# Three of the four dense experts of the untyped attention's mixture moved into its score loop

## The edit

Three experts are cut into 72 slices, one for each round of the score loop (each expert 6 units of four tiles, each unit four slices: two of the first layer, two of the second; the 25th tile goes with the last unit). Each engine does its part of a slice inside its step of the round. The answers go to DRAM. While the gates are computed they are read back with the last expert's weights. Behind the gates the fourth expert runs alone, and VectorE adds the three stored answers times their gates. The score loop of this stage is written out instead of rolled. The rest of the second list is sent beside the typed attention's weights (60 columns) and sums (126), the type order is written beside the softmax sums, and some buffers change place. The core of the diff:

```diff
+    def place(self, n):
+        unit, part = n // self.STEPS, n % self.STEPS
+        e, u = unit // self.units, unit % self.units
+        return e, u, part, u == self.units - 1
+
...
+    def store(self, sp, n):
+        if not 0 <= n < self.slices:
+            return
+        e, u, part, last = self.place(n)
+        if part == 2 and u == 0 and e and e + 1 < self.experts:
+            self.load(sp, e + 1)
+        if part >= 2:
+            done = self.tiles_before(n)
+            for k in range(3 if last and part == 3 else 2):
+                t = u * 4 + 2 * (part - 2) + k
+                sp.wait_ge(self.answered, done + k + 1)
+                sp.dma_start(self.answers[e, t * P:(t + 1) * P, :], self.y[:, (done + k) % self.RING, :]
+                             ).then_inc(self.stored[(done + k) % self.RING], 16)
+
...
+    def multiply(self, pe, n):
+        if not 0 <= n < self.slices:
+            return
+        nc, fc = self.nc, self.fc
+        e, u, part, last = self.place(n)
+        q, mids, tiles = e % 2, self.mids_before(n), self.tiles_before(n)
+        if part < 2:
+            if u == 0 and part == 0:
+                pe.wait_ge(self.loaded[q], 32 * (e // 2 + 1))
+            for b in range(2):
+                f = 2 * part + b
+                if part:
+                    pe.wait_ge(self.read, mids + b - 1)
+                elif tiles:
+
+                    pe.wait_ge(self.answered, tiles if u == 0 or b else tiles - 2)
+                for k in range(2):
+                    mm = nc.tensor.matmul(self.ps[b][:], self.wm[q][:, k, f * P:(f + 1) * P],
+                                          self.xt[:, k, u * self.WIDE:(u + 1) * self.WIDE], start=(k == 0), stop=(k == 1))
+                mm.then_inc(self.multiplied, 1)
+            return
+        b = part - 2
+        if part == 2:
+            pe.wait_ge(self.read, mids)
+        elif last:
+            pe.wait_ge(self.read, mids)
+        for k2 in range(2):
+            at = (2 * b + k2) * P
+            for k in range(fc):
+                mm = nc.tensor.matmul(self.ps[b][:, k2 * D:(k2 + 1) * D], self.h[:, k, at:at + P], self.wl[q][:, k, :],
+                                      start=(k == 0), stop=(k == fc - 1))
+            mm.then_inc(self.finished, 1)
+        if last and part == 2:
+            for f in range(fc):
+                for k in range(2):
+                    mm = nc.tensor.matmul(self.ps[1][:, f * P:(f + 1) * P], self.wm[q][:, k, f * P:(f + 1) * P],
+                                          self.xt[:, k, (NT - 1) * P:NT * P], start=(k == 0), stop=(k == 1))
+                mm.then_inc(self.multiplied, 1)
+        if last and part == 3:
+            pe.wait_ge(self.answered, tiles)
+            for k in range(fc):
+                mm = nc.tensor.matmul(self.ps[0][:, 0:D], self.h_last[:, k, :], self.wl[q][:, k, :],
+                                      start=(k == 0), stop=(k == fc - 1))
+            mm.then_inc(self.finished, 1)
+
+    def activate(self, act, n):
+        if not 0 <= n < self.slices:
+            return
+        nc, fc = self.nc, self.fc
+        e, u, part, last = self.place(n)
+        mids, tiles = self.mids_before(n), self.tiles_before(n)
+        if part < 2:
+            for b in range(2):
+                f = 2 * part + b
+                act.wait_ge(self.multiplied, mids + b + 1)
+                if part == 0 and b == 0 and tiles:
+                    act.wait_ge(self.finished, tiles)
+                nc.scalar.activation(self.h[:, f, :], self.ps[b][:], ACT.Gelu, bias=self.b1s[:, e, f:f + 1]
+                                     ).then_inc(self.read, 1)
+        elif last and part == 2:
+            for f in range(fc):
+                act.wait_ge(self.multiplied, mids + fc)
+                nc.scalar.activation(self.h_last[:, f, :], self.ps[1][:, f * P:(f + 1) * P], ACT.Gelu,
+                                     bias=self.b1s[:, e, f:f + 1]).then_inc(self.read, 1)
+
+    def answer(self, dve, n):
+        if not 0 <= n < self.slices:
+            return
+        nc = self.nc
+        e, u, part, last = self.place(n)
+        if part < 2:
+            return
+        done = self.tiles_before(n)
+        for k in range(3 if last and part == 3 else 2):
+            bank, at = (self.ps[part - 2], k * D) if k < 2 else (self.ps[0], 0)
+            slot, turn_ = (done + k) % self.RING, (done + k) // self.RING
+            dve.wait_ge(self.finished, done + max(k + 1, 2))
+            if turn_:
+                dve.wait_ge(self.stored[slot], 16 * turn_)
+            nc.vector.tensor_tensor(self.y[:, slot, :], bank[:, at:at + D], self.b2s[:, e, :], ALU.add
+                                    ).then_inc(self.answered, 1)
+
+
...
@@ -2102,13 +2260,22 @@
                                  row_to_all(e.ends16[n * R * P:(n + 1) * R * P])).then_inc(spread_ends[n % DEEP], 16)
                 for n in range(3):
                     fetch(n)
+                if along is not None:
+                    along.load(sp, 0)
+                    along.load(sp, 1)
                 for n in range(rounds):
                     if n + 3 < rounds:
                         fetch(n + 3)
+                    if along is not None:
+                        along.store(sp, n - 2)
                     if at.put_by is not None:
                         sp.wait_ge(gathered[n % DEEP], (n // DEEP + 1) * 16 * R)
                         sp.dma_start(at.put_by[:, n * R:(n + 1) * R, :],
                                      rows[n % DEEP][:, :, at.value_at:at.value_at + HV]).then_inc(stored[n % DEEP], 16)
+                if along is not None:
+                    along.store(sp, rounds - 2)
+                    along.store(sp, rounds - 1)
+                    along.all_stored(sp)
                 if at.put_by is not None:
                     for u in range(DEEP):
                         sp.wait_ge(stored[u], 16 * (rounds // DEEP))
@@ -2137,6 +2304,9 @@
                             act.wait_ge(gathered[r.slot], (r.turn + 1) * 16 * R)
                             nc.scalar.copy(at.held[:, ds(r.n * R, R), :],
                                            rows[r.slot][:, :, at.value_at:at.value_at + HV]).then_inc(kept, 1)
+                    if along is not None:
+                        along.activate(act, r.c - 1)
+                    if r.there:
                         act.wait_ge(scored, r.n + 1)
                         if r.looped or r.c >= 2:
                             act.wait_ge(turned, r.n - 1)
@@ -2150,7 +2320,7 @@
                         if before.looped or before.c >= 2:
                             act.wait_ge(broadcast, (before.n - 1) * PAIRS)
                         nc.scalar.copy(turned3[before.slot % 2][:], pt[0:PICK_ROWS, 0:P]).then_inc(copied, 1)
-                rolling(act, step, rounds)
+                in_turn(act, step, rounds, along is None)
 
             @block.tensor
             def _(pe):
@@ -2191,7 +2361,9 @@
                                          sc3[before.slot % 2][:].rearrange("p k r h -> p (k r h)"),
                                          kit.ident16[:], start=True, stop=True).then_inc(turned, 1)
                     lay_out(1)
-                rolling(pe, step, rounds)
+                    if along is not None:
+                        along.multiply(pe, r.c)
+                in_turn(pe, step, rounds, along is None)
 
             @block.vector
             def _(dve):
@@ -2218,6 +2390,8 @@
                             dve.wait_ge(summed, r.n + 1)
                             dve.wait_ge(gathered[r.slot], (r.turn + 1) * 16 * R)
                             nc.vector.tensor_tensor(mine, mine, key, ALU.add).then_inc(mixed, 1)
+                    if along is not None:
+                        along.answer(dve, r.c - 1)
                     reduce(0)
                     if r.there:
                         dve.wait_ge(mixed, r.n + 1)
...
+def last_expert(nc, kit, nm, xt, e, w1, w2, w_there, b1s, row, earlier, there, gates, x):
...
+            @block.tensor
+            def _(pe):
+                pe.wait_ge(w_there, 48)
+                for j in range(ROUNDS):
+                    for half in range(2):
+                        for f in range(fc):
+                            g = j * groups + half * fc + f
+                            if g >= RING:
+                                pe.wait_ge(read, g - RING + 1)
+                            for k in range(2):
+                                mm = nc.tensor.matmul(ps[g % RING][:, 0:CHUNK], w1[:, k, f * P:(f + 1) * P],
+                                                      xt[:, k, (j * 2 + half) * CHUNK:(j * 2 + half + 1) * CHUNK],
+                                                      start=(k == 0), stop=(k == 1))
+                            mm.then_inc(multiplied, 1)
+                    for u in range(U):
+                        t = j * U + u
+                        half = 0 if (u + 1) * P <= CHUNK else 1
```

(156 more changed lines are left out.)

46 lines of the change are left out of this document (37 added, 9 removed).

## What the kernel has to compute

```python
h = (x_flat @ W_gat).reshape(M, HEADS, NUM_EXPERTS)
a_src = (h * att_src).sum(-1)
a_dst = (h * att_dst).sum(-1)
e = jax.nn.leaky_relu(a_src[src] + a_dst[dst], negative_slope=0.2)
e_max = jax.ops.segment_max(e, dst, num_segments=M)
ee = jnp.exp(e - e_max[dst])
denom = jax.ops.segment_sum(ee, dst, num_segments=M)
...
scores = _layernorm(agg, ln_gamma, ln_beta).reshape(M, HEADS, NUM_EXPERTS).mean(1)
topk_s, topk_i = jax.lax.top_k(scores, TOP_K)
w = jax.nn.softmax(topk_s, axis=-1)
for ei in range(NUM_EXPERTS):
    g = jnp.where(topk_i == ei, w, 0.0).sum(-1)
    hh = jax.nn.gelu(x @ W1[ei] + b1[ei], approximate=False)
    out = out + g[..., None] * (hh @ W2[ei] + b2[ei])
```

## Where the time went without the edit

| | us | share |
|---|---|---|
| time, median | 6601.27 | |
| span of the profiled execution | 6235.3 | |
| TensorE busy | 4642.0 | 74% |
| VectorE busy | 3534.9 | 57% |
| GpSimd busy | 2468.4 | 40% |
| ScalarE busy | 1673.7 | 27% |

### Its profile

One profiled execution on the slowest core, in us unless ns is written; L12 is line 12 of the kernel. 1 busy time (PEld: TensorE's weight loads), 2 busy tenths in 40 slices (PEclk: granted clock), 3 DMA queues, 4 the chain that ended last, 5 costly groups with the idle time before them and its releaser, 6 DMA issues. The chain is left out here.

```text
span 6235.3 us, 89789 instructions
## 1 busy us (share of the span) xinstructions
PE 4642.0 (74%) x23352; PEld 3272.4 (52%) x23409; DVE 3534.9 (57%) x7052; ACT 1673.7 (27%) x3879; POOL 2468.4 (40%) x2746
## 2 busy tenths in 40 slices
PE   5876878755459977666569889999999495465558
PEld 2213435544347733445446667777777363355546
DVE  8988983656673354999848634441111333555544
ACT  0954643411112233111100233332222121200022
POOL 0857966557528733777400000001111201377700
PEclk8998999855559988788769989999999598676779
DMA  0002438412110068999847210003333331233300
GB/s 30 2 11 98 167 140 258 153 31 35 41 55 15 1 216 316 337 320 324 229 162 236 81 23 10 10 28 131 100 102 99 92 98 58 65 102 103 99 20 21
DMA packets 401474, 688.78 MB, mean 110 GB/s; under 512 B 116811, under 2 KB 286930, under 8 KB 396650
## 3 DMA queue, kind: packets, MB, share of 16 engines
q1 hardware_dynamic: 302786, 430.80, 21.5%
q0 software_dynamic: 98304, 255.53, 13.3%
q10 hardware_dynamic: 192, 0.15, 0.0%
HBM read 453.27 MB, written 233.01 MB: 110 GB/s over the span
## 5 line engine op out<-in xcount | busy, mean ns | idle before, releaser
L3325 POOL CAST sagel_piece<-x 128x1600 fp32r<-128x1600 f16 (+1 forms) x75 | 112.3, 1498 | 1608.0 <-DMA x<-counts 1165.0
L517 POOL DMA_INDIRECT back_sorted<-back_space x391 | 412.3, 1055 | 239.1 <-POOLq L1713 170.0
L1027 POOL DMA_INDIRECT wsum_a_rows<-table,edge_src x416 | 414.6, 997 | 225.3 <-issue 119.1
L2127 POOL DMA_INDIRECT big<-hgt_table,edge_key x448 | 423.6, 945 | 199.1 <-issue 139.7
L1041 PE MATMUL wsum_a_ps<-wsum_a_hot,wsum_a_rows 128*128 128x128 f32 x1664 | 320.7, 371 | 238.0 <-DMA wsum_a_rows<-table,edge_src 142.4
L1041 PEld LDWEIGHTS wsum_a_ps<-wsum_a_hot,wsum_a_rows 128*128 128x128 f32 x1664 | 294.7, 274 | 264.1 <-DVE big L1068 183.8
L517 POOL DMA_INDIRECT own_sorted<-big x256 | 289.7, 1132 | 291.6 <-issue 290.7
L3381 PE MATMUL sagel_ps<-sagel_piece,sagel_high 128*128 128x512 f32 (+1 forms) x1050 | 400.3, 389 | 0.8 <-issue 0.8
L2175 PE MATMUL hgt_s_pq<-big 128*128 x1344 | 246.0, 347 | 188.7 <-DVE hgt_s_tmp L2214 155.1
L3381 PE MATMUL sagel_ps<-sagel_piece,sagel_low 128*128 128x512 f32 (+1 forms) x1050 | 380.8, 376 | 0.0
L722 PE MATMUL cnt_ps<-cnt_hot_s,cnt_hot_d 128*128 128x512 bf16 (+1 forms) x1736 | 311.7, 333 | 79.7 <-DVE cnt_hot_s L704 73.0
(11 more groups left out here) (968 smaller groups left out, 10862.5 us busy)
## 6 DMA issues: line engine op xcount, KB each, us to landing
hgt_edge_values<-big SPq DMA_DIRECT2D x112, 512.0 KB
big<-hgt_edge_values SPq DMA_DIRECT2D x112, 512.0 KB, 3.7
x<-counts SPq DMA_DIRECT2D x75, 400.0 KB, 3.1
x<-counts SPq DMA_DIRECT2D x75, 384.0 KB, 3.0
counts<-big SPq DMA_DIRECT2D x25, 832.0 KB
counts<-big SPq DMA_DIRECT2D x25, 768.0 KB
big<-counts SPq DMA_DIRECT2D x30, 640.0 KB
counts_turned<-big SPq DMA_DIRECT2D x30, 640.0 KB, 3.8
```

The lines of the kernel that those rows point to most:

```text
L517: self.nc.gpsimd.indirect_dma_start(self.e.dram, bass.IndirectOffsetOnAxis(ap=self.adr[:, c:c + 1], axis=0), self.rec[:, c, :], None).then ...
L1027: nc.gpsimd.indirect_dma_start(rows[n % DEEP][:, u, :], None, table, bass.IndirectOffsetOnAxis(ap=e.src[:, g:g + 1], axis=0)).then_inc(gat ...
L2127: nc.gpsimd.indirect_dma_start(rows[n % DEEP][:, u, :], None, at.table, bass.IndirectOffsetOnAxis(ap=at.index[:, g:g + 1], axis=0)).then_i ...
```

## Timing with the edit

Faster: a run takes 2.3% less time than it did.

The kernel went from 6601.41 to 6449.41 us in the median (four runs of each); the ratio is 0.9773, interval 0.9754 to 0.9792, so 2.3% or 152 us faster. The forecast was 6425 us, between 6345 and 6550.

The account below looks back on a forecast made before the run. The expert stretch was taken as bound by TensorE, the score loop as paced by GpSimd's gathers and a chain through VectorE. 6601 - 290 + 100 + 10 = 6421, say 6425 us, between 6345 and 6550.

Parts of the forecast that it names:

- The experts' stretch: Behind the gates: one expert left, about 90 us, instead of four in 354 us; with the 28 us wait, about 290 us removed.
- the wait for weights: Ahead of the four experts: TensorE stood 28.4 us for weights; asking for them while the gates are computed removes about 28 us.
- VectorE's 75 added scalings: Behind the gates: 75 extra scalings of stored answers, at 0.44 us each, fit under the one expert left.
- The loop's growth: Untyped score loop: three experts raise 362 us to 460, a mean round near 6.4 us, so 100 us are given back.
- These rounds: Half of the score loop's rounds, those following a second-layer slice: VectorE waits for it, TensorE for the reductions; about 7.5 us.
- The loop's own matmuls: Score loop: they need about 1.6 us of full clock; with a 3.6 us slice, 5.2 us a round where nothing else interferes.
- The way to a slower kernel: Score loop: clock stays at 0.50, some 800 us with waits, about 6750 us in all; chance of a slower kernel 0.07.
- Nearly the full clock: Score loop: the fuller TensorE is granted nearly the full clock instead of 0.50.
- The sends: Typed attention's weights and sums: at about 1.5 us each, 60 fit into 111 us, 126 into 256; 10 us allowed for contention.

## Looking back

### Why the prediction was right, and which of its terms were not

**Outcome and main cause.** The time was 6449 us where 6425 was forecast. Three of four experts left a stretch that they bound and went into a loop in which TensorE was busy 202 of 476 us, at a granted clock of 0.50. In two traces that differ by the change alone (both kernels have one more register instruction in some waits), the stretch from the first expert matmul behind the gates to the typed tables fell from 433.8 to 152.5 us, 281 less, and the score loop with its tail grew from 476.3 to 588.2 us, 112 more. With 19 us elsewhere and 1 us ahead this is the whole difference of 149 us. With the slices taken out of the loop the program took some 142 us less, so the moved work costs there 40 to 50% of what it cost before.

**The experts' stretch, forecast 290 us, measured 281.** The parts were 354 - 90 for three experts and 28.4 us for the wait for weights. The second part was misread. That wait stood in one row with the whole time in which TensorE had nothing to do between the softmax sums and the first expert matmul, and the weights were only the last thing to come. With the weights asked for early TensorE still stood 33.7 us there, released by the softmax of the gates. The stretch of the maxima, softmax sums and gates did not shrink, it grew by 10 us. What made up for it is that the four experts' stretch was longer in the comparable trace than in the one that was read (361 us between its first and last first-layer matmul, against 342). VectorE's 75 added scalings did fit: from the last expert matmul to the next stage's first it was 46.6 us with them and 47.1 without. (The operations that they were priced by average 0.43 us, 109 over 254, and not 0.44.)

**The loop's growth, forecast 100 us, measured 112 with its tail.** The mechanism was named: VectorE waits for a second-layer slice before its two maxima of 1.22 us each, and TensorE for the maxima. It was shown twice. With the answers added behind the maxima the loop fell from 567 to 499 us and the kernel by 76 us. With half of each slice's matmuls it fell to 478 us, and only the rounds that add answers got shorter, from 10.0 to 7.4 us. The sizes were off. These rounds were forecast at 7.5 us and took 9.8 in the mean, the others at 5.2 and took 5.5, so the loop was 557 us and not 460. Two things that the forecast did not have make up the 2.3 us, by this trace's records. In 13 of the 36 adding rounds VectorE began its add 3.7 to 5.2 us after the slice's last matmul, 62 us in all or 1.7 a round. And 17 of the 36 slices took 4.3 to 5.9 us where 3.6 was put for all, 23 us in all or 0.6 a round. (The loop's own matmuls were put at about 1.6 us a round of full clock; 198 us at 0.50 over 72 rounds give 1.4.) The loop without the change was 464 us from first to last round, in a run like the timed ones, and not 357, the same measure in the trace that the forecast read as 362. Its rounds at the two places took 7.1 and 6.2 us, against 10.0 and 5.6 with the slices in the comparable trace, so that the slices added 3.0 us to the one half and took 0.5 from the other. The difference of the two, forecast at about 100 us and measured at 102 from first to last round, is what counts for the sum, and there the errors cancelled. That was luck, not reading: a loop that has pauses anyway could have taken more of the new work into them.

**The clock.** The way to a slower kernel was a clock that stays at its lower level in the loop. It did not: 0.86 over the loop, with TensorE 71% busy, against 0.50, its lower level, at 55%. The typed loop's 0.81 and the sums' 0.99 had pointed that way. With the slices halved it was 0.76, without them 0.50. "Nearly the full clock" did not hold for every slice: one that came soon after TensorE had stood 6.4 us had 0.69 and took 5.3 us, another had 1.00 and took 3.7.

**The sends.** Forecast was 10 us for moving the second list's sends beside the typed attention's weights and sums. The claim that 126 sends fit into the sums did not hold: they followed each other in 2.1 us and not 1.5, and the last began at 3628.9 us, 12 us after the sums' last matmul began at 3617.3. VectorE took up the next step 16.5 us after that matmul, where it had been 1.2 us before, and from the last round of the typed score loop to the sums' last matmul it was 396.6 us where it had been 395.0. So this term was about 17 us, an estimate from the two traces, as no run left the sends out. In the two comparable traces this cost does not show, as the added register instruction makes the sums 40 us longer and the sends end inside them; the 9 us between the typed tables and the end there are for the greater part (5.9) a longer typed score loop.

**Writing the loop out** was left out of the forecast, and rightly: alone it gave 6692.7 us against 6700.3. The Trainium skill, in "Runtime: NRT & Kernel Launch", section "Instruction fetch mechanics", says that a taken branch to a page outside the current window stalls the engine, one reason for unrolling in full. In this loop the two traces differ by 12 us, 464 against 452, and the two times by less than their intervals, so that rule had hardly a price here.

**What stays open** is the pauses. VectorE often starts its next operation 4 to 5 us after the recorded end of the matmul that it waits for. It does not start late on its own account: the semaphore count that it waits for rises late. In the trace of the kernel after, the last matmul of one slice is recorded as ended at 1565.18 us, the count rises at 1570.21, and VectorE starts at 1570.23. In seven traces of eight, rolled and written out, with and without slices, 21 to 68% (by trace and loop) of the rises in the two score loops that come from TensorE are more than 1.5 us behind the recorded end of such a matmul, and none of those that come from VectorE or ScalarE. In the first trace of before none of TensorE's 699 are. In the typed loop most of the pauses end 1.3 to 2.0 us after GpSimd's last gather of a run. Whether the matmuls end later than recorded, as their ends are modelled, or only their signals, and what the gathers have to do with it, no run here tells, and none was aimed at it. In a stage that the change leaves alone the pauses are alike in both kernels: the typed score loop was 817 us in one and 823 in the other.

### What to carry to other kernels

Work that does not depend on a gate can be laid into an earlier loop whose engine is idle, and it costs there where its result is awaited: some 261 us of matmuls (three quarters of 348) cost 112, 68 us of the loop went when the waiting engine did its own maxima first, and with half of the matmuls only the rounds that await them got shorter. Put the wait for a foreign result at the end of an engine's step. Before a span is read as a base, hold it against the timed runs: here it was 366 us short, and the two score loops in it, 357 and 600 us from first to last round, are 464 and 817 us in a trace that agrees with its time.

### What the runs showed that was not expected

The same loop can run at two paces. In the first trace of before the typed score loop moved 311 GB/s with rounds of 5.2 us; in a trace that agrees with its timed run the rounds are 5.2, 9.7, 5.7 and 9.4 us in turn and the loop is 817 instead of 600 us. Sends of GpSimd followed each other in 1.5 us beside the experts, 1.7 beside the typed weights and 2.1 beside its sums, where VectorE was 84% busy and the DMA engines 0.76; in the sums a send instruction often took 1.5 to 1.9 us instead of 0.97. And the same kernel before took 6601, 6665 and 6595 us on three occasions, each within 0.15% in itself, so kernels measured on different occasions are compared through the kernel before and never directly.
